# Convolution mixer and six-block MLP on eight cores: the turns of A's mix and B's q moved inside convolution pieces, two loads to ACT's queue, eps to DVE, one split to POOL

## The chip, the cores and the metric

The kernel runs on the 8 NeuronCores of one Trainium2 chip. Every core runs the same program on its own data, without talking to the others. The time is the device time of the slowest core in microseconds (us). The profile pages are of one profiled execution and show the slowest core of it, core 2, unless said otherwise.

## What is computed

The input x has the shape (8, 256, 512), the context has the same. First a gated mixer runs, with one layer norm, and then six MLP blocks:

```python
x = x + tanh(g_xattn) * mixer(k=ctx, v=ctx, q=layernorm(x), ssm_kernel, D)
x = x + tanh(g_ffn) * ffn(layernorm(x), W1, B1, W2, B2, LN_G, LN_B)

# mixer, per head of 8 channels i, j, along the 512 positions l
kv = k[i] * v[j]                                  # all pairs of channels
y  = causal_convolution(kv, ssm_kernel) + kv * D
out[j] = sum_i(y[i, j] * q[i])

# ffn, six times (no norm behind the sixth)
x = gelu(x @ W1.T + b1) @ W2.T + b2 + x           # 512 -> 2048 -> 512
x = layernorm(x) * g + b
```

## The kernel before, in words

A core holds four heads of eight channels for all batches, which is 256 rows of 512, as two row tiles of 128: A and B. The engines are PE (TensorE), DVE (VectorE), ACT (ScalarE), POOL (GpSimd) and SP (SyncE, which here only issues DMAs). Each engine's program is written out by hand in its own block, and it runs strictly in that order; semaphores tie the engines together.

**Mixer.** PE turns the context of a tile (`turn_context`), ACT spreads it into `cT`, and DVE and POOL multiply pairs of channels (`near_pairs`, `far_pairs`). The convolution is a matmul of a Toeplitz block of taps (`lags`, one 128 x 512 tile per head, read from `taps` with a shift of one element per partition) by the pairs (`conv(T, h, lt)`, line L551, 128 x 288 each). `conv(T, h, 0)` has one matmul, 1 has two, 2 has three and 3 has four. There are eight units, numbered 4T + 2h + piece: the first piece of a head is lt 0 and 3, the second lt 1 and 2, so that each unit has five matmuls. A is units 0 to 3, B is units 4 to 7; the fourth piece is unit 3, the sixth unit 5. Before a head's first matmul, DVE has to add the skip term into its lags (`add_skip`, L961), which needs the lags' DMA and ACT's `anti_skip`; and ACT's `anti_skip` needs PE's `spread_row`, which needs the two tiny `row` DMAs. `keep_warm(n)` is n matmuls of the identity into a bank that nobody reads (L641).

In parallel, DVE takes the statistics of x (`first_stats`, the first thing in its program), the first norm is worked out by DVE and POOL, ACT writes the normalised `qn`, PE turns it (`turn_q`, L523) and ACT spreads it into `qT` (L696). Then DVE multiplies each finished unit by q (`products`, L983 to L995), and the eight terms are added up by POOL for the even units (`add_up`, L868, L870, L388) and by DVE for the odd ones (`add_up`, L1005, L1007, L388) into `mixT`. PE turns the mix back (`turn_out`, L563), DVE adds it to x (`add_mix`, L1015) and runs the norm in front of the MLP (`norm`, L1029 to L1040), and PE turns the result (`turn`, L575).

**Norm.** DVE makes mean and variance; POOL adds eps (L859) and raises to -0.5 (L860, `variance_power`); DVE polishes the power with one step of Newton and writes `xn` (L1040). Within the norm of A in front of the MLP DVE puts the first half of unit 4's products while POOL works.

**MLP.** The weights come over SP's DMA queue in pieces of 128 x 1024 (`w_raw`, 512 KB), and each is used either as it is in fp32 (`up` and `down_plain`, L597 and L618) or as three products with a high and a low part (L609 to L611, L634 to L636). ACT makes the high part (`split_hi`, L737), and DVE the low part (`split_lo`, L403) as `w_raw - w_hi`. Semaphores `w_hi_ready` and `w_lo_ready` count them in one fixed order. SP issues the first eight weight pieces at once; those that go into the memory freed by the mixer wait for `y1_ready`, that is for `add_mix` of both tiles, and later ones wait for the pieces that they replace.

The order of PE around the change, the last part of the mixer, is written out in the block `tensor`:

```python
conv(A, 1, 1)
conv(A, 1, 2)
turn_q(B)
conv(B, 0, 0)
...
conv(B, 0, 2)
turn_out(A)
conv(B, 1, 0)
conv(B, 1, 3)
keep_warm(4)
turn(0, A)
```

Of the kernel before, what the change touches and what calls it, by code (L numbers as in the profile page):

```python
# [35 lines left out]
def mixer_mlp_kernel(nc, x, ctx_in, gates, taps, skip, w1, w2, bias1, bias2, gamma, beta, gamma_cols, beta_cols, out):  # L36
# [68 lines left out]
    def units(L):  # L105
        return [(t, who) for what, t, who in steps(L) if what == "up"]
# [46 lines left out]
    for item in EARLY_SPLITS[:2] + [s for L in range(NL) for t, who in units(L) for s in lo_behind(L, t, who)]:  # L153
        lo_no[item] = len(lo_no) + 1
# [41 lines left out]
    with ExitStack() as ctx:  # L196
# [155 lines left out]
        w_lo_ready = sem("w_lo_ready")  # L352
        fin_ready = sem("fin_ready")
# [10 lines left out]
        def norm_no(L, X):  # L364
            return 2 * L + X + 1
# [40 lines left out]
        def wait_split(eng, item):  # L406
            eng.wait_ge(w_lo_ready, lo_no[item])

        def hidden_lo(eng, L, t, who):
# [6 lines left out]
            else:  # L416
                full = ps[:, h_bank(n), 2 * P:2 * P + wide]
            eng.tensor_tensor(h_lo[:, t, c], full, h_hi[:, t, c].bitcast(F32), ALU.subtract  # L418
                              ).then_inc(h_ready[lo_engine(L, t, who)], 1)

# [4 lines left out]
        def _(sp):  # L425
# [38 lines left out]
            def load_lags(h):  # L464

                sp.dma_start(lags[:, h, :], bass.AP(tensor=taps.tensor, offset=h * taps.shape[1] + 1,
                                                    ap=[[1, P], [1, D]])).then_inc(dma_lags[h], 16)

            sp.dma_start(ca[:, A, :], ctx_in[A]).then_inc(dma_c[A], 16)
            sp.dma_start(y1[:, A, :], x[A]).then_inc(dma_x[A], 16)  # L470
            load_lags(0)
            sp.dma_start(y1[:, B, :], x[B]).then_inc(dma_x[B], 16)
            load_lags(1)
            sp.dma_start(ca[:, B, :], ctx_in[B]).then_inc(dma_c[B], 16)
            load_lags(2)
            load_lags(3)
# [32 lines left out]
        def _(pe):  # L509
# [144 lines left out]
            keep_warm(10)  # L654
# [7 lines left out]
            conv(A, 1, 1)  # L662
            conv(A, 1, 2)
            turn_q(B)
            conv(B, 0, 0)
            conv(B, 0, 3)
            conv(B, 0, 1)
            conv(B, 0, 2)
            turn_out(A)
            conv(B, 1, 0)  # L670
            conv(B, 1, 3)
            keep_warm(4)
# [18 lines left out]
        def _(act):  # L691
# [87 lines left out]
            def spread_gate_and_skip():  # L779
# [5 lines left out]
                for h in range(HEADS):  # L785
                    act.activation(anti_skip[:, h, :], anti[:], ACT.Identity, scale=gate_skip[:, 2 + h:3 + h]
                                   ).then_inc(anti_skip_ready, 1)
                    if h == 0:
                        squares(A, 1)

            act.dma_start(row[:, 0:2], bass.AP(tensor=gates.tensor, offset=0, ap=[[0, 1], [1, 2]])
                          ).then_inc(dma_row, 16)
            act.dma_start(row[:, 2:2 + HEADS], bass.AP(tensor=skip.tensor, offset=0, ap=[[0, 1], [1, HEADS]])
                          ).then_inc(dma_row, 16)
            act.wait_ge(const_ready, 1)
# [39 lines left out]
        def _(pool):  # L835
# [20 lines left out]
            def variance_power(L, X):  # L856

                pool.wait_ge(stats2, norm_no(L, X))
                link(pool.tensor_scalar(var_eps[:], mv2[:, 1:2], EPS, None, ALU.add))  # L859
                pool.tensor_tensor(ln2[:, 0:1], var_eps[:], half_power[:], ALU.pow).then_inc(power_ready, 1)  # L860

            def add_up(unit):
# [8 lines left out]
                last_sum(pool, unit, halves).then_inc(terms_summed["pool"], 1)  # L871

# [54 lines left out]
            add_up(4)  # L927
            add_up(6)
# [17 lines left out]
        def _(dve):  # L946
# [71 lines left out]
            def norm(L, X, meanwhile=None):  # L1018
# [11 lines left out]
                dve.bn_aggr(mv2[:], st2[:]).then_inc(stats2, 1)  # L1030
                mean = mv2[:, 0:1]
                power, half, tmp, rstd = [ln2[:, i:i + 1] for i in range(4)]
                dve.wait_ge(stats2, norm_no(L, X))
                link(dve.tensor_scalar(half, mv2[:, 1:2], EPS, -0.5, ALU.add, ALU.mult))
# [64 lines left out]
            split_lo(dve, EARLY_SPLITS[0])  # L1099
# [88 lines left out]
```

## Time and profile before

| what | us |
|---|---|
| median of 3 runs | 342.79 |
| lowest and highest of them | 325.41 and 342.86 |
| profiled execution, device time | 324.71 |
| its span on the slowest core (core 2) | 322.8 |
| its spans on the eight cores | 319.9 to 322.8 |
| busy on core 2: PE, DVE, ACT, POOL | 314.0, 221.1, 192.1, 122.1 |

A span runs from the first to the last instruction of a core. The device time of the profiled execution lies 1.91 us above the span of its slowest core. In the timelines a row is a run of like instructions: its start, how long it lasted, engine, line, operation and operands, and in brackets how long the engine had stood idle in front of it and what ended that. A matmul of fp32 operands is counted there as two.

### The profile page before, as it was taken

To read this page: it belongs to the slowest core of one execution; us is meant where nothing else is said; L and a number is where in the kernel's file an instruction comes from. 1 tells how busy PE (TensorE), PEld (TensorE's weight loads), DVE (VectorE), ACT (ScalarE), POOL (GpSimd) and SP (SyncE) were. 2 spreads that over 40 slices of the span, in tenths; PEclk is the share of its full clock that TensorE was granted. 3 is DMA by queue.
4 is the path that set the end of the run, shared out by engine and by line. 5 is a ranking of instruction groups with operands and counts; after the bars stand their busy time and mean duration, and the time that the engine had idled before them with its cause. 6 is when DMAs were issued, how large, how long until landed. Compare 5 with 4: busy or idle time off the path is not lost.

```text
span 322.8 us, 5638 instructions; the slowest of 8 cores (319.9 to 322.8 us)
## 1 busy us (share of the span) xinstructions
PE 314.0 (97%) x2006; PEld 277.4 (86%) x2006; DVE 221.1 (68%) x424; ACT 192.1 (60%) x373; POOL 122.1 (38%) x185
## 2 busy tenths in 40 slices
PE   7989999997999999999999999999999999999996
PEld 7867869996889998899998899998899988899984
DVE  2996978756669964679863679754599645699521
ACT  4453227856279972379871499761599840799420
POOL 2493660000398000596001594003692003899100
PEclk9999999999999999999999999999999999999999
DMA  6993049999628999238999059996079893060001
GB/s 150 301 264 110 0 76 266 251 344 297 232 50 191 260 280 255 109 106 142 314 278 286 18 143 193 255 317 233 3 178 268 297 259 140 14 186 2 0 2 65
DMA packets 18176, 57.59 MB, mean 178 GB/s; under 512 B 2404, under 2 KB 2660, under 8 KB 18148
## 3 DMA queue, kind: packets, MB, share of 16 engines
q1 hardware_dynamic: 18000, 57.09, 63.0%
q8 instruction: 17, 0.28, 0.3%
q14 instruction: 11, 0.09, 0.2%
q10 hardware_dynamic: 148, 0.13, 0.1%
HBM read 56.69 MB, written 0.52 MB: 177 GB/s over the span
## 4 chain that ended last, share of the span: by engine, by line
PE 89%; DMA 5%; DVE 3%; ACT 1%; issue 0%; POOL 0%; DVEq 0%; POOLq 0%
PE ps L634 13%; PE ps L636 13%; PE ps L635 13%; PE ps L597 11%; PE ps L609 9%; PE ps L611 9%; PE ps L610 9%; DMA w_raw<-w 5%; PE ps L551 5%; PE ps L641 2%; PE ps L575 2%; PE ps L618 2%; DVE w_lo_a L403 1%; DVE h_lo L418 0%; DVE w_lo L403 0%
## 5 line engine op out<-in xcount | busy, mean ns | idle before, releaser
L609 PE MATMUL ps<-xT_hi,w_hi 128*128 128x256 f32 x300 | 83.2, 277 | 0.0
L611 PE MATMUL ps<-xT_hi,w_lo 128*128 128x256 f32 x300 | 83.2, 277 | 0.0
L610 PE MATMUL ps<-xT_lo,w_hi 128*128 128x256 f32 x300 | 83.1, 277 | 0.0
L757 ACT ACTIVATE h_hi<-ps,b 128x256 fp32r<-128x256 f32 (+1 forms) x111 | 49.4, 445 | 43.8 <-PE ps L611 32.9
L859 POOL TENSOR_SCALAR var_eps<-mv 128x1 f32<-128x1 f32 x12 | 2.6, 217 | 158.0 <-DVE mv L1030 158.0
L609 PEld LDWEIGHTS ps<-xT_hi,w_hi 128*128 128x128 f32 x300 | 56.3, 188 | 3.4
L610 PEld LDWEIGHTS ps<-xT_lo,w_hi 128*128 128x128 f32 x300 | 56.4, 188 | 2.9
L418 DVE TENSOR_TENSOR h_lo<-ps,h_hi 128x256 fp32r<-128x256 f32 (+1 forms) x101 | 38.5, 384 | 29.3 <-ACT ps L758 29.1
L611 PEld LDWEIGHTS ps<-xT_hi,w_lo 128*128 128x128 f32 x300 | 56.3, 188 | 0.0
L758 ACT ACTIVATE ps<-ps,b 128x256 f32<-128x256 f32 (+1 forms) x101 | 42.9, 425 | 0.0
L634 PE MATMUL ps<-w_hi_b,h_hi 128*128 128x512 f32 x96 | 38.2, 398 | 1.9 <-DVE h_lo L418 1.9
L636 PE MATMUL ps<-w_hi_b,h_lo 128*128 128x512 f32 x96 | 37.8, 394 | 0.0
L635 PE MATMUL ps<-w_lo_b,h_hi 128*128 128x512 f32 x96 | 37.6, 392 | 0.0
L634 PE MATMUL ps<-w_hi_a,h_hi 128*128 128x512 f32 x90 | 37.3, 414 | 0.0
L403 DVE TENSOR_TENSOR w_lo<-w_raw,w_hi 128x1024 fp32r<-128x1024 f32 x26 | 32.6, 1253 | 5.5 <-ACT w_hi L737 5.4
L635 PE MATMUL ps<-w_lo_a,h_hi 128*128 128x512 f32 x90 | 35.6, 396 | 0.0
L636 PE MATMUL ps<-w_hi_a,h_lo 128*128 128x512 f32 x90 | 35.4, 393 | 0.0
L890 POOL TENSOR_TENSOR base<-base,vec_both 128x128 f32<-128x128 f32 x40 | 34.2, 885 | 0.8
L770 ACT ACTIVATE xT_full<-ps,b_cols,g_cols 128x128 f32<-128x128 f32 x20 | 8.1, 454 | 43.7 <-PE ps L575 43.7
L597 PEld LDWEIGHTS ps<-xT_full,w_raw 128*128 128x128 f32 x240 | 28.4, 192 | 2.9 <-issue 2.3
L403 DVE TENSOR_TENSOR w_lo_a<-w_raw,w_hi_a 128x1024 fp32r<-128x1024 f32 x20 | 25.5, 1277 | 7.0 <-ACT w_hi_a L737 6.5
L884 POOL TENSOR_TENSOR base<-xn,vec_both 128x128 f32<-128x128 f32 x40 | 29.3, 762 | 0.1
(104 smaller groups left out, 552.5 us busy)
## 6 DMA issues: line engine op xcount, KB each, us to landing
w_raw<-w SPq DMA_DIRECT2D x71, 512.0 KB, 13.8
w_raw_late<-w SPq DMA_DIRECT2D x25, 512.0 KB, 11.1
vec_b<-bias SPq DMA_DIRECT2D x6, 256.0 KB, 12.5
vec_both<-gamma SPq DMA_DIRECT2D x5, 256.0 KB, 10.1
vec_both<-beta SPq DMA_DIRECT2D x5, 256.0 KB, 10.0
lags<-taps SPq DMA_DIRECT2D x4, 256.0 KB, 8.9
ca<-ctx_in SPq DMA_DIRECT2D x2, 256.0 KB, 6.1
y<-x SPq DMA_DIRECT2D x2, 256.0 KB, 5.9
```

The costliest lines, as they stand in the source:

```text
L403: eng.tensor_tensor(flat(lo), flat(raw), flat(hi).bitcast(F32), ALU.subtract).then_inc(w_lo_ready, 1)
L418: eng.tensor_tensor(h_lo[:, t, c], full, h_hi[:, t, c].bitcast(F32), ALU.subtract).then_inc(h_ready[lo_engine(L, t, who)], 1)
L597: last = pe.matmul(ps[:, bank, 0:P], raw_pair("w1", L, t // 2)[:, t % 2, c * P:(c + 1) * P], xT_full[:, c, cols(who)], start=(c == 0), sto ...
L609: pe.matmul(acc_h, hi, xT_hi[:, c, :], start=(c == 0), stop=False)
L610: pe.matmul(acc_h, hi, xT_lo[:, c, :], start=False, stop=False)
L611: last = pe.matmul(acc_h, lo, xT_hi[:, c, :], start=False, stop=(c == LC - 1))
L634: pe.matmul(acc, h_hi[:, t, rows], hi, start=(t == 0), stop=False)
L635: pe.matmul(acc, h_hi[:, t, rows], lo, start=False, stop=False)
L636: pe.matmul(acc, h_lo[:, t, rows], hi, start=False, stop=(t == NH - 1)).then_inc(down_done, 1)
L757: act.activation(h_hi[:, t, c], source, ACT.Gelu, bias=bias)
L758: act.activation(into, source, ACT.Gelu, bias=bias).then_inc(gelu_done, 1)
L890: last = pool.tensor_tensor(into, into, vec_beta[:, part], ALU.add)
```

## The change

Six edits, and nothing else:

1. `turn_q(B)` stands ahead of `conv(A, 1, 2)`, the second half of the fourth piece, and no longer behind it.
2. `turn_out(A)` stands ahead of `conv(B, 0, 2)`, the second half of the sixth piece, and no longer behind it.
3. The second warm-up block has 7 matmuls for 10, and the `keep_warm(4)` in front of `turn(0, A)` is gone.
4. The lags of heads 0 and 1 are issued on ACT's queue, head 0 ahead of the two `row` loads and head 1 behind them. SP's queue keeps the rest in its order.
5. In each of the twelve norms DVE adds eps to the variance (one more instruction on DVE in front of the semaphore `stats2`), and POOL only raises it to -0.5. DVE's `half` is made of the sum.
6. The low part of the first `w2` pair is made by POOL, in four parts of 256 columns between `add_up(4)` and `add_up(6)`, under a semaphore of its own. Before, DVE made it in one instruction between `add_up(7)` and `add_mix(B)`.

```diff
@@ wait_split
-            eng.wait_ge(w_lo_ready, lo_no[item])
+            if item == EARLY_SPLITS[0]:
+                eng.wait_ge(first_lo_ready, 1)
+            else:
+                eng.wait_ge(w_lo_ready, lo_no[item])
@@ sync
             sp.dma_start(ca[:, A, :], ctx_in[A]).then_inc(dma_c[A], 16)
             sp.dma_start(y1[:, A, :], x[A]).then_inc(dma_x[A], 16)
-            load_lags(0)
             sp.dma_start(y1[:, B, :], x[B]).then_inc(dma_x[B], 16)
-            load_lags(1)
             sp.dma_start(ca[:, B, :], ctx_in[B]).then_inc(dma_c[B], 16)
@@ tensor
             spread_row()
-            keep_warm(10)
+            keep_warm(7)
...
             conv(A, 1, 1)
+            turn_q(B)
             conv(A, 1, 2)
-            turn_q(B)
             conv(B, 0, 0)
             conv(B, 0, 3)
             conv(B, 0, 1)
+            turn_out(A)
             conv(B, 0, 2)
-            turn_out(A)
             conv(B, 1, 0)
             conv(B, 1, 3)
-            keep_warm(4)
             turn(0, A)
@@ scalar
+            load_lags(act, 0)
...
+            load_lags(act, 1)
             act.wait_ge(const_ready, 1)
@@ gpsimd, variance_power
-                link(pool.tensor_scalar(var_eps[:], mv2[:, 1:2], EPS, None, ALU.add))
@@ gpsimd, new
+            def first_split_lo():
+
+                item = EARLY_SPLITS[0]
+                pool.wait_ge(w_hi_ready, hi_no[item])
+                raw, hi, lo = [flat(view) for view in split_views(item)]
+                for c in range(LC):
+                    part = slice(c * D // 2, (c + 1) * D // 2)
+                    last = pool.tensor_tensor(lo[:, part], raw[:, part], hi[:, part].bitcast(F32), ALU.subtract)
+                last.then_inc(first_lo_ready, 1)
@@ gpsimd, order
             add_up(4)
+            first_split_lo()
             add_up(6)
@@ vector, norm
-                dve.bn_aggr(mv2[:], st2[:]).then_inc(stats2, 1)
+                link(dve.bn_aggr(mv2[:], st2[:]))
...
+                dve.tensor_scalar(var_eps[:], mv2[:, 1:2], EPS, None, ALU.add).then_inc(stats2, 1)
                 dve.wait_ge(stats2, norm_no(L, X))
-                link(dve.tensor_scalar(half, mv2[:, 1:2], EPS, -0.5, ALU.add, ALU.mult))
+                link(dve.tensor_scalar(half, var_eps[:], -0.5, None, ALU.mult))
@@ vector, order
             add_up(7)
-            split_lo(dve, EARLY_SPLITS[0])
             add_mix(B)
```

PE's order from the first convolution matmuls to the turn of A's normalised rows, before. The rows with `qn` are `turn_q`, the one with `mixT` is `turn_out(A)`, the one with `xn` is `turn(0, A)`, and L641 is `keep_warm`:

```order
L641 MATMUL ps<-ident 128x128 x10
L551 MATMUL ps<-pairs,lags 128x288 x4
L523 MATMUL ps<-ident,qn 128x128 x4
L551 MATMUL ps<-pairs,lags 128x288 x6
L515 MATMUL ps<-ident,ca 128x128 x4
L551 MATMUL ps<-pairs,lags 128x288 x10
L523 MATMUL ps<-ident,qn 128x128 x4
L551 MATMUL ps<-pairs,lags 128x288 x10
L563 MATMUL ps<-ident,mixT 128x128 x4
L551 MATMUL ps<-pairs,lags 128x288 x5
L641 MATMUL ps<-ident 128x128 x4
L575 MATMUL ps<-ident,xn 128x128 x4
```

The same stretch of PE now:

```order
L643 MATMUL ps<-ident 128x128 x7
L553 MATMUL ps<-pairs,lags 128x288 x4
L525 MATMUL ps<-ident,qn 128x128 x4
L553 MATMUL ps<-pairs,lags 128x288 x6
L517 MATMUL ps<-ident,ca 128x128 x4
L553 MATMUL ps<-pairs,lags 128x288 x7
L525 MATMUL ps<-ident,qn 128x128 x4
L553 MATMUL ps<-pairs,lags 128x288 x10
L565 MATMUL ps<-ident,mixT 128x128 x4
L553 MATMUL ps<-pairs,lags 128x288 x8
L577 MATMUL ps<-ident,xn 128x128 x4
```

Both turns have moved three convolution matmuls forward: 10, 10 and 5 around them have become 7, 10 and 8.

POOL between the norm power of A and that of B, before:

```order
L859 TENSOR_SCALAR var_eps<-mv 128x1
L860 TENSOR_TENSOR ln<-var_eps,half_power 128x1
L868 TENSOR_TENSOR halves<-prod 128x512
L870 TENSOR_TENSOR halves<-halves 128x256
L388 TENSOR_TENSOR mixT<-halves 128x2x64
L868 TENSOR_TENSOR halves<-prod 128x512
L870 TENSOR_TENSOR halves<-halves 128x256
L388 TENSOR_TENSOR mixT<-halves 128x2x64
L859 TENSOR_SCALAR var_eps<-mv 128x1
L860 TENSOR_TENSOR ln<-var_eps,half_power 128x1
```

The same stretch of POOL now, in the new line numbers:

```order
L862 TENSOR_TENSOR ln<-var_eps,half_power 128x1
L870 TENSOR_TENSOR halves<-prod 128x512
L872 TENSOR_TENSOR halves<-halves 128x256
L389 TENSOR_TENSOR mixT<-halves 128x2x64
L882 TENSOR_TENSOR w_lo_a<-w_raw,w_hi_a 128x256 x4
L870 TENSOR_TENSOR halves<-prod 128x512
L872 TENSOR_TENSOR halves<-halves 128x256
L389 TENSOR_TENSOR mixT<-halves 128x2x64
L862 TENSOR_TENSOR ln<-var_eps,half_power 128x1
```

The four parts of the split stand between the sums of unit 4 and of unit 6, and the additions of eps are gone.

The head of ACT's program now (`row` are the gates and the skip factors):

```order
L427 DMA lags<-taps 128x512
L793 DMA row<-gates 1x2
L795 DMA row<-skip 1x4
L427 DMA lags<-taps 128x512
L799 ACT_TABLE_LOAD
L799 ACTIVATE table_first<-half_power 128x1
```

Before, it began with the two `row` loads; both loads of lags have come in around them.

## Rows read from the trace of the kernel before

**Rows 1.** the page, part 1: busy us, share of the span, instructions

```profile
PE 314.0 (97%) x2006; PEld 277.4 (86%) x2006; DVE 221.1 (68%) x424; ACT 192.1 (60%) x373; POOL 122.1 (38%) x185
```

**Rows 2.** all cores: span and mean granted TensorE clock

```profile
core 0: 321.9 us, clock 0.999
...
core 2: 322.8 us, clock 0.998
...
core 6: 319.9 us, clock 1.000
```

**Rows 3.** timeline of PE, core 2: start us, us busy

```profile
5.48 3.59 PE L641 MATMUL ps<-ident 128*128 128x128 f32 x20
...
19.49 0.60 PE L523 MATMUL ps<-ident,qn 128*128 128x128 f32 x4
...
21.14 5.09 PE L551 MATMUL ps<-pairs,lags 128*128 128x288 f32 x20 [1.05 <-ACT qT L696]
...
26.07 0.60 PE L563 MATMUL ps<-ident,mixT 128*128 128x128 f32 x4
...
28.93 1.05 PE L641 MATMUL ps<-ident 128*128 128x128 f32 x8
...
30.78 0.66 PE L575 MATMUL ps<-ident,xn 128*128 128x128 f32 x4 [0.79 <-DVE xn L1040]
...
40.60 0.63 PE L563 MATMUL ps<-ident,mixT 128*128 128x128 f32 x4 [0.31 <-issue]
```

**Rows 4.** the same, core 1: the second warm-up block

```profile
5.29 2.50 PE L641 MATMUL ps<-ident 128*128 128x128 f32 x20
```

**Rows 5.** timeline of DVE, core 2

```profile
5.61 0.69 DVE L951 BATCH_NORM_STATS2 st<-y 128x6 f32<-128x512 f32 x1 [5.61 <-DMA y<-x]
...
8.02 0.29 DVE L961 TENSOR_TENSOR lags<-anti_skip,lags 128x128 f32<-128x128 f32 x1 [0.77 <-DMA lags<-taps]
...
23.33 0.49 DVE L388 TENSOR_TENSOR mixT<-vec_both 128x128 f32<-128x128 f32 x1
...
26.77 0.75 DVE L1015 SCALAR_TENSOR_TENSOR y<-ps,gate_tanh,y 128x512 f32<-128x512 f32 x1 [2.95 <-PE ps L563]
...
28.50 0.15 DVE L1034 TENSOR_SCALAR ln<-mv 128x1 f32<-128x1 f32 x1
...
40.20 0.29 DVE L388 TENSOR_TENSOR mixT<-vec_both 128x128 f32<-128x128 f32 x1
...
40.41 1.22 DVE L403 TENSOR_TENSOR w_lo_a<-w_raw,w_hi_a 128x1024 fp32r<-128x1024 f32 x1
```

**Rows 6.** windows, core 2: busy per engine, clock, DMA share, GB/s

```profile
3.00:4.00 1.00, 1.00 (x7) 1.00 (x7) 0.00 (x0) 0.04 (x1) 0.00 (x0) 1.00 0.96 191
```

**Rows 7.** timeline of SP's queue, core 2; then time to landing of the lags

```profile
1.16 0.42 SPq L470 DMA_DIRECT2D y<-x  x1
...
DMA to landing us min/median/max: 6.4/8.9/9.8
```

**Rows 8.** timeline of POOL, core 2

```profile
28.56 0.22 POOL L859 TENSOR_SCALAR var_eps<-mv 128x1 f32<-128x1 f32 x1 [3.00 <-DVE mv L1030]
...
33.75 0.78 POOL L388 TENSOR_TENSOR mixT<-halves 128x128 f32<-128x128 f32 x1
...
36.95 1.27 POOL L868 TENSOR_TENSOR halves<-prod 128x512 f32<-128x512 f32 x1 [2.41 <-DVE prod L995]
...
38.30 0.73 POOL L870 TENSOR_TENSOR halves<-halves 128x256 f32<-128x256 f32 x1
...
39.11 0.78 POOL L388 TENSOR_TENSOR mixT<-halves 128x128 f32<-128x128 f32 x1
```

**Rows 9.** line L882 (POOL, 128 columns): min, median, max of one

```profile
L882 POOL TENSOR_TENSOR base<-xn,vec_b x8: 452/454/1432, 44.2 to 48.8; 128x128 f32<-128x128 f32 x8
```

**Rows 10.** timelines of ACT and PE at the one late wait, core 2

```profile
71.62 1.06 ACT L737 ACTIVATE w_hi_a<-w_raw 128x1024 fp32r<-128x1024 f32 x1 [3.18 <-DMA w_raw<-w]
...
74.42 0.47 PE L634 MATMUL ps<-w_hi_b,h_hi 128*128 128x512 f32 x1 [1.86 <-DVE h_lo L418]
```

More of the change, by code:

```diff
@@ L152, in mixer_mlp_kernel @@
     w1_items = [s for s in hi_no if s[0] == "w1"]
-    for item in EARLY_SPLITS[:2] + [s for L in range(NL) for t, who in units(L) for s in lo_behind(L, t, who)]:
+    for item in EARLY_SPLITS[1:2] + [s for L in range(NL) for t, who in units(L) for s in lo_behind(L, t, who)]:
         lo_no[item] = len(lo_no) + 1
@@ L352, in mixer_mlp_kernel @@
         w_lo_ready = sem("w_lo_ready")
+        first_lo_ready = sem("first_lo_ready")
         fin_ready = sem("fin_ready")
@@ L419, in hidden_lo, with load_lags @@
                               ).then_inc(h_ready[lo_engine(L, t, who)], 1)
+        def load_lags(eng, h):
+            eng.dma_start(lags[:, h, :], bass.AP(tensor=taps.tensor, offset=h * taps.shape[1] + 1,
+                                                 ap=[[1, P], [1, D]])).then_inc(dma_lags[h], 16)
         block = ctx.enter_context(nc.Block())
@@ L462, in load_vectors @@
                 sp.dma_start(vec_b2[:], across(bias2, L)).then_inc(dma_vec, 16)
-            def load_lags(h):
-                sp.dma_start(lags[:, h, :], bass.AP(tensor=taps.tensor, offset=h * taps.shape[1] + 1,
-                                                    ap=[[1, P], [1, D]])).then_inc(dma_lags[h], 16)
             sp.dma_start(ca[:, A, :], ctx_in[A]).then_inc(dma_c[A], 16)
             sp.dma_start(y1[:, A, :], x[A]).then_inc(dma_x[A], 16)
-            load_lags(0)
             sp.dma_start(y1[:, B, :], x[B]).then_inc(dma_x[B], 16)
-            load_lags(1)
             sp.dma_start(ca[:, B, :], ctx_in[B]).then_inc(dma_c[B], 16)
-            load_lags(2)
-            load_lags(3)
+            load_lags(sp, 2)
+            load_lags(sp, 3)
             load_w2(0, 0, 1)
```

## Prediction

> **What bounds the kernel now.** I read the page first, then the cores, then PE's timeline, then those of DVE, POOL and the queues. PE is busy for 314.0 us of the 322.8 us span of the slowest core [rows 1, 2]. Only the 8.8 us in which PE stands still, and the filler that it runs, can be won. On core 2 the early idle pieces are 1.05 us ahead of B's first convolution, 0.79 us ahead of the turn of A's normalised rows and 0.31 us ahead of the turn of B's mix [rows 3]; later there is one of 1.86 us, where ACT has waited 3.18 us for a weight piece [rows 10]. All of the change, apart from eps, lies in the first 41 us, so the question is how much earlier PE passes the turn of B's mix, which stood at 40.60 [rows 3], and what is kept of that.
>
> Who sets the pace there? From 8.02, where it has waited 0.77 us for lags, DVE works almost without a gap until its sum of unit 3 ends at 23.33 + 0.49 = 23.82; then it stands still for 2.95 us until PE has turned A's mix [rows 5]. That turn starts at 26.07 [rows 3], 2.25 us after the sum that it needs. This is the slack the change goes for: PE comes late to the turn because it is behind the wait of 1.05 us and behind three convolution matmuls. After the turn DVE is again the pace: it runs from 26.77 to 40.20 + 0.29 = 40.49 without a gap that a row shows, and PE's turn of B's mix starts 0.11 us behind that [rows 3, 5].
>
> **The sum, part by part (core 2, profiled execution).**
>
> *The two turns.* One turn and five matmuls of 288 columns last 28.93 - 26.07 = 2.86 us. Eight records of the identity last about 1 us [rows 3], so four of a turn are about 0.45, and a matmul is (2.86 - 0.45) / 5 = 0.48 us. With q of B turned three matmuls (1.45 us) ahead, ACT's spreading (about 1.5 us from the turn's start at 19.49 to the matmul at 21.14, [rows 3]) lies beside them and the wait of 1.05 goes. A's mix is three matmuls earlier too. PE alone would reach that turn at 26.07 - 1.05 - 1.45 = 23.57. DVE's sum ends at 23.82, and 0.11 on top is 23.93. So DVE is late next: the turn starts 26.07 - 23.93 = 2.14 us earlier, if DVE's stretch before it does not move. The three matmuls behind each turn are not lost, they run while DVE adds A's mix and normalises.
>
> *The start of DVE's stretch.* It starts with x of A landing at 5.61, and 1.64 us of work later (8.02 - 0.77 - 5.61) DVE is ready to add the skip; the lags came 0.77 us later [rows 5]. On ACT's queue, issued first, lags of head 0 are no longer last. But they now move beside the context of A, ahead of x. One tile of 256 KB at 191 GB/s, with the DMA engines 0.96 busy [rows 6], is 1.37 us. Bounds: x still lands at 5.61, which wins 0.77; or x comes two tiles later, at 8.35, and DVE adds the skip at 9.99, which loses 1.97. I take x at 6.0, near the first end, as x is still second in SP's queue and was issued at 1.16 [rows 7]: DVE is ready at 7.64, a gain of 0.38. Head 1's lags, the gates and the skip factors come behind head 0's. They were on time before; the skip factors have until PE's second warm-up at 5.48 [rows 3], and a delay of theirs below about 1.5 us falls beside DVE's first 1.64 us.
>
> The Trainium skill ("DMA: Bandwidth & Descriptors", section "Queues, rings and completion order") says that each DMA engine takes turns between the queues it has work for, a packet at a time. By that rule two queues halve each other, and x would land at least one tile late, at 6.98; DVE would then add the skip at 8.62 and not at 7.64, which is 0.98 us off my sum. No row of before has two loaded queues, so it stands as a rival below.
>
> *Filler.* Three warm-up matmuls less are 3/10 of 3.59 us, 1.08 us on core 2, and 3/10 of 2.50, 0.75 us, on core 1 [rows 3, 4]. Rows 1 give a granted clock of 0.998 and above, the upper level of 2.4 GHz, yet the same block takes 44% longer on one core; the clock comes up late on some cores. The next matmul needs the lags, so it is DVE that counts and I put this at 0, except on a core whose clock comes up so late that PE is behind DVE. The other four (1.05 us, [rows 3]) stood in front of a wait of 0.79, so 0 as well. That wait stays: PE now gets to the turn of A's rows 0.45 + 8 x 0.48 = 4.3 us behind the start of the mix's turn, and the rows are ready 30.78 - 26.07 = 4.71 us behind it [rows 3]. PE idles 0.4 to 0.6 us there in place of filler and 0.79.
>
> *eps.* DVE gets one instruction more of 0.15 us [rows 5], about 0.20 with its link; POOL loses one of 0.22, about 0.30 with the gap. In the first norm DVE's products cover POOL, so DVE's 0.20 counts: +0.20. In the other eleven POOL is waited for and the chain gets 0.1 shorter, but PE has no wait at a norm after 41 us: 0.
>
> *The split on POOL.* It leaves DVE's path in front of the mix of B, which is 1.14 us, but PE's turn of the mix was already there, so add_mix(B) gains only some 0.25 us (the split ended at about 41.55, and 40.60 + (26.77 - 26.07) = 41.30) [rows 3, 5]. On POOL, the sum of unit 4 ends at 33.75 + 0.78 = 34.53. Four parts of 256 columns at 0.73, as the row of 256 columns at 38.30 has, are 2.92: POOL is free at 37.45 instead of 36.95, and its sum of unit 6, which lasted 39.11 + 0.78 - 36.95 = 2.94, ends at 40.39 against DVE's 40.49 [rows 5, 8]. So the cover is 0.1 us thick. Bounds: 0, or each part as slow as L882's slowest, 1.43 us for 128 columns [rows 9], at twice the columns 2.86, which is 4 x 2.86 - 2.92 = 8.5 us more. The median of L882, 0.45, is the nearer row, as in this stretch DVE multiplies out of PSUM. I take +0.4.
>
> The Trainium skill ("SBUF — State Buffer", section "SBUF: two separate sides") says that a DVE instruction with two SBUF inputs and a GpSimd one lock each other out for the whole instruction. Its rule would make the last sums of both engines, both from SBUF, take turns, where now they overlap only in part; by it the turn of B's mix is up to the 1.27 us of L868 [rows 8] later. The row of L882 (454 against 1432 ns) agrees that something of this kind happens.
>
> *The late wait.* The loads behind it start with add_mix(B), which moves with PE's turn and 0.25 us more. So of the 1.86 us [rows 10] 0.25 goes.
>
> Sum: -2.14 - 0.38 + 0.20 + 0.4 - 0.25 = -2.17 us. The span of core 2 becomes 322.8 - 2.2 = 320.6, and with the 1.91 us around it 322.5 us. Core 0 [rows 2] is 0.9 us behind core 2 in span and gains at least as much, so it stays behind. The profiled execution took 324.71, close to the lowest of the runs shown, 325.41; the other two took 342.8, so the median is 18 us above. The sum is about the first kind. Nothing in the change decides which of the two a run falls into; in one of the second kind the same 2.2 us would leave about 340.6. I keep that in the outer range and not in the forecast.
>
> **Rivals.**
>
> *The late wait is the bound.* If the weight piece at 71.62 lands when it did, because the DMA engines and not SP's start limit it, PE meets it 2.2 us earlier and waits as much longer: 324.6. For it: the 3.18 us that ACT waits [rows 10]. Against: the loads start earlier by as much.
>
> *Two queues share evenly.* x lands a tile to two late, at 7 to 8.35. DVE adds the skip at 8.6 to 10.0, and the sum loses 1.0 to 2.35 of its 2.17: 323.5 to 324.9. For it: the engines are already 0.96 busy [rows 6]. Against: the load of x is issued before head 1's lags.
>
> *All covers hold.* No wait on POOL, x at 5.61, and the late wait gone. Of its remaining 1.61 us I count 1.2, since another core is then the slowest: 322.5 - 0.4 - 0.4 - 1.2 = 320.5. Against: it needs three things at once.
>
> *Slower: the split on POOL becomes the bound.* Place: between the sums of units 4 and 6. Price: each 0.1 us by which a part exceeds 0.75 moves the turn of B's mix by 0.4 us. The gain without this term is 2.57 us, and the cover is 2.92 + 0.1, so it decides from (2.57 + 3.02) / 4 = 1.4 us a part. At 2.0 us a part, between the two bounds, the end is at 324.71 - 2.57 + (8.0 - 3.02) = 327.1; at 2.86 it is 330.6. For it: L882's slowest. Against: L868 and L870 keep their length beside DVE's products [rows 8].
>
> **How the numbers follow.** Forecast 0.58; the late wait 0.13; shared queues 0.14; all covers hold 0.09; slower by the split 0.06. Its own range is 320.5 to 325.0. The outer range is 320.3 to 341.0, as two of three runs shown lie 18 us higher and a median may do so again. A measurement of this kernel tells about 2%, which is 6.5 us, from no change. For faster by that, nearly all of PE's 8.8 us would have to go: 0.05. Slower by that (331.2) needs the split above its bound of 2.86 us a part, or several losses at once: 0.03. Within 2%: 0.92.
>
> **What would show it.** Right: no wait ahead of B's first convolution; the turn of A's mix at about 23.6 and waiting a few tenths on DVE's sum; DVE's 2.95 us gone; the turn of B's mix at about 38.7; four parts of 0.7 to 0.9 us on POOL. Wrong: x of A landing after 7; POOL's sum ending last ahead of B's mix by more than 0.5 us; a late wait that has grown by 2 us.

## The result and the profile after

| what | before | after |
|---|---|---|
| median of 13 runs each, us | 342.52 | 325.92 |
| lowest, us | 323.82 | 325.47 |
| profiled execution, us | 324.71 | 325.92 |
| its spans on the eight cores | 319.9 to 322.8 | 321.1 to 323.9 |

The ratio of like runs is 1.0041 with an interval of 1.0024 to 1.0059: the changed kernel is slower by 0.4%, some 1.3 us, a change of under 2%, but its whole interval lies above 1. (The two medians can't be compared: seven of the thirteen runs of before fell among the slow ones near 342.5, where some cores have a lower granted clock, none of the changed kernel did, and this ratio and all below leave such runs out.) I had forecast 322.5, a gain of 0.7%.

The spans first; core 2 is now the fastest and core 3 the slowest, and core 3 was among the fastest before:

```profile
core 2: 321.1 us, clock 1.000
...
core 3: 323.9 us, clock 1.000
```

PE's timeline of core 3 after the change, which answers to [rows 3] (start us, us busy, and in brackets the idle time ahead and its end):

```profile
1.69 2.50 PE L643 MATMUL ps<-ident 128*128 128x128 f32 x10 [1.69 <-POOL ident L928]
...
7.58 1.12 PE L517 MATMUL ps<-ident,ca 128*128 128x128 f32 x4 [3.40 <-DMA ca<-ctx_in]
...
9.15 3.35 PE L643 MATMUL ps<-ident 128*128 128x128 f32 x14
...
12.29 3.10 PE L553 MATMUL ps<-pairs,lags 128*128 128x288 f32 x8
...
22.42 0.60 PE L525 MATMUL ps<-ident,qn 128*128 128x128 f32 x4
...
22.85 5.22 PE L553 MATMUL ps<-pairs,lags 128*128 128x288 f32 x20
...
28.33 0.63 PE L565 MATMUL ps<-ident,mixT 128*128 128x128 f32 x4 [0.25 <-DVE mixT L389]
...
33.24 0.66 PE L577 MATMUL ps<-ident,xn 128*128 128x128 f32 x4 [0.41 <-DVE xn L1054]
...
43.57 0.63 PE L565 MATMUL ps<-ident,mixT 128*128 128x128 f32 x4 [0.83 <-POOL mixT L389]
```

PE stands still for 3.40 us until A's context has landed, at 7.58. In before this wait does not exist: the eight cores start these transposes at 3.97 to 4.16, and now at 5.45 to 7.58. The warm-up of 7 matmuls then takes 3.35 us, which is 0.48 each, and the first four matmuls of the convolution 3.10 us. PE still has the pace of its first microseconds, when five matmuls took 2.50 us, and has not come up to the 0.25 us a matmul that core 1 had in its second warm-up before [rows 4]. On all eight cores these 7 matmuls take 2.99 to 3.36 us. DVE has added the skip by 10.69 + 0.28 = 10.97, but PE, behind its warm-up, starts the convolution only at 12.29. The waits that the change went for are as forecast: no wait ahead of B's first matmul at 22.85, 0.25 us ahead of the turn of A's mix, 0.41 ahead of the turn of A's rows. The wait ahead of the turn of B's mix has grown from 0.31 to 0.83 us.

DVE on the same core, which answers to [rows 5]:

```profile
9.13 0.69 DVE L964 BATCH_NORM_STATS2 st<-y 128x6 f32<-128x512 f32 x1 [9.13 <-DMA y<-x]
...
10.69 0.28 DVE L974 TENSOR_TENSOR lags<-anti_skip,lags 128x128 f32<-128x128 f32 x1
...
27.69 0.49 DVE L389 TENSOR_TENSOR mixT<-vec_both 128x128 f32<-128x128 f32 x1
...
29.05 0.75 DVE L1028 SCALAR_TENSOR_TENSOR y<-ps,gate_tanh,y 128x512 f32<-128x512 f32 x1 [0.87 <-PE ps L565]
...
30.78 0.15 DVE L1046 TENSOR_SCALAR var_eps<-mv 128x1 f32<-128x1 f32 x1
...
37.31 0.70 DVE L389 TENSOR_TENSOR mixT<-vec_both 128x128 f32<-128x128 f32 x1
...
41.48 1.07 DVE L1018 TENSOR_TENSOR vec_both<-prod 128x512 f32<-128x512 f32 x1
...
43.18 0.29 DVE L389 TENSOR_TENSOR mixT<-vec_both 128x128 f32<-128x128 f32 x1
```

x of A lands at 9.13. DVE adds the skip right behind its first work, at 10.69: the wait for lags is gone, since everything else is later than they are. The 2.95 us in front of the mix of A have shrunk to 0.87. The added instruction for eps is the one at 30.78. Two sums are longer than they were: L389 at 37.31 takes 0.70 us where unit 7's takes 0.29, and L1018 takes 1.07.

POOL, which answers to [rows 8]: the four parts of the split, and the end of its sum of unit 6.

```profile
36.96 3.01 POOL L882 TENSOR_TENSOR w_lo_a<-w_raw,w_hi_a 128x256 fp32r<-128x256 f32 x4
...
42.08 0.78 POOL L389 TENSOR_TENSOR mixT<-halves 128x128 f32<-128x128 f32 x1
```

Four parts in 3.01 us. POOL's sum ends at 42.86 and DVE's at 43.18 + 0.29 = 43.47, 0.10 us ahead of PE's turn at 43.57. The bracket in PE's row names POOL, but POOL had been done for 0.7 us: PE waits for both semaphores, and DVE came last.

Means over the eight cores put the loss in one place (each column is the mean start of that step; in the last, the mean span):

| kernel | context turned | x lands | first convolution | A's mix turned | B's mix turned | span |
|---|---|---|---|---|---|---|
| before | 4.02 | 4.82 | 8.67 | 25.94 | 40.46 | 320.9 |
| after | 6.14 | 8.36 | 11.07 | 26.62 | 41.87 | 322.2 |

The start loses 2.40 us. DVE's skip is only 1.91 us later (9.91 against 8.00 in the mean) although x is 3.53 us later, as the wait for lags is gone; the rest is PE's late warm-up. From the first convolution to the turn of A's mix 1.72 us are won (17.27 to 15.55); from there to the turn of B's mix 0.73 is lost (14.52 to 15.25).

### The profile page after: what moved, and what is told of

Same layout as the page of the kernel before. It is cut to its first block, busy times and chain, and to the rows that moved or that the text cites. A ratio compares the mean times of both kernels' runs of the same rounds, so it can differ in the third digit from the quotient of the medians.

```text
span 323.9 us, 5613 instructions; the slowest of 8 cores (321.1 to 323.9 us)
## 1 busy us (share of the span) xinstructions
PE 314.2 (97%) x1992; PEld 276.6 (85%) x1992; DVE 224.4 (69%) x435; ACT 192.2 (59%) x373; POOL 115.6 (36%) x177
## 4 chain that ended last, share of the span: by engine, by line
PE 89%; DVE 4%; POOL 2%; DMA 2%; issue 1%; DVEq 0%
PE ps L636 13%; PE ps L637 13%; PE ps L638 13%; PE ps L611 11%; PE ps L599 11%; PE ps L613 11%; PE ps L612 11%; DMA ca<-ctx_in 2%; PE ps L553 2%; PE ps L577 2%; PE ps L620 1%; PE ps L643 1%; DVE prod L1008 1%; DVE prod L996 1%; POOL halves L870 1%
## 5 line engine op out<-in xcount | busy, mean ns | idle before, releaser
L862 POOL TENSOR_TENSOR ln<-var_eps,half_power 128x1 f32<-128x1 f32 x12 | 6.6, 548 | 162.1 <-DVE var_eps L1046 162.1
L404 DVE TENSOR_TENSOR w_lo<-w_raw,w_hi 128x1024 fp32r<-128x1024 f32 x26 | 33.7, 1296 | 5.4 <-ACT w_hi L738 5.3
L599 PE MATMUL ps<-xT_full,w_raw 128*128 128x128 f32 x240 | 29.3, 277 | 0.0
L902 POOL TENSOR_TENSOR base<-base,vec_both 128x128 f32<-128x128 f32 x40 | 28.6, 744 | 0.8
```

Source lines behind the costliest of these rows:

```text
L404: eng.tensor_tensor(flat(lo), flat(raw), flat(hi).bitcast(F32), ALU.subtract).then_inc(w_lo_ready, 1)
L599: last = pe.matmul(ps[:, bank, 0:P], raw_pair("w1", L, t // 2)[:, t % 2, c * P:(c + 1) * P], xT_full[:, c, cols(who)], start=(c == 0), sto ...
```

## The experiments

Fifteen runs. The theory after the result: the two loads on ACT's queue hold up A's context and x, and this costs more than the turns win. The rival: the late start is something of those executions, and the loss is in POOL's split and DVE's extra instruction. Ratios are to the kernel before on the same chip, over like runs.

**one_queue**: undo the loads, keep all else.

```diff
             sp.dma_start(y1[:, A, :], x[A]).then_inc(dma_x[A], 16)
+            load_lags(sp, 0)
             sp.dma_start(y1[:, B, :], x[B]).then_inc(dma_x[B], 16)
+            load_lags(sp, 1)
...
-            load_lags(act, 0)
...
-            load_lags(act, 1)
```

> The changed kernel with the lags of heads 0 and 1 back on SP's queue in their old places; the other five edits stay. Theory (two loaded queues delay A's context and x, and this alone costs more than the rest wins): the first transposes of the context start at about 4.0 us and not at 5.5 to 7.6, the turn of A's mix at 23.5 to 24 us, the turn of B's mix at about 38.8, and the time is 2.5 to 3 us below the changed kernel and 1.5 to 2.5 us below the kernel before, ratio to before 0.993 to 0.996. Rival (the late context is something of those executions, and the loss comes from POOL's split and the added DVE instruction): the time stays at 1.004 of before.

Measured: 323.23 us, ratio 0.9956 (0.9927 to 0.9985). PE on its slowest core, 7:

```profile
3.98 1.06 PE L519 MATMUL ps<-ident,ca 128*128 128x128 f32 x4
...
9.27 2.21 PE L555 MATMUL ps<-pairs,lags 128*128 128x288 f32 x8 [0.93 <-DVE lags L974]
...
24.88 0.63 PE L567 MATMUL ps<-ident,mixT 128*128 128x128 f32 x4 [0.25 <-DVE mixT L389]
...
40.14 0.63 PE L567 MATMUL ps<-ident,mixT 128*128 128x128 f32 x4 [0.84 <-POOL mixT L389]
```

The context is on time at 3.98. Over the cores the turn of A's mix starts at 23.99 and that of B's at 39.26, 1.95 and 1.20 us ahead of before, and the mean span is 319.8. The theory holds. Against the changed kernel the turn of A's mix is 2.63 us earlier, and the traces split this in two: DVE's skip comes 1.95 us earlier (7.96 against 9.91), and from there to the first convolution matmul pass 0.50 us instead of 1.16.

**two_queues_only**: the kernel before with the two loads moved, nothing else.

> The kernel before with the two loads of lags moved to ACT's queue and nothing else. Theory: the context comes 1.5 to 3.5 us later on every core, the first convolution matmul moves from 8.0-10.0 to 10.5-13 us, nothing behind it wins this back, and the time is 2 to 3.5 us above before, ratio 1.007 to 1.011. Rival (the queues are harmless and the loss is elsewhere): ratio 1.000, within 0.002.

Measured: 327.89 us, ratio 1.0101 (1.0066 to 1.0135), with the first convolution at 11.2 to 13.4. PE on its slowest core, 1, waits like this:

```profile
6.69 1.12 PE L513 MATMUL ps<-ident,ca 128*128 128x128 f32 x4 [2.50 <-DMA ca<-ctx_in]
```

The edit alone costs 1.0%, and the rest of the change wins 0.4%. Both halves of the theory are shown. But the late DMAs are not all of it. The mean first convolution is 3.50 us later than in before (12.17 against 8.67), and DVE's skip only 1.64 (9.64 against 8.00): the other 1.86 us is PE, whose ten warm-up matmuls take 3.86 to 4.64 us here, and which is ready 2.2 us after DVE.

**lags_second**: one queue, but head 0's lags between the context and x.

```diff
             sp.dma_start(ca[:, A, :], ctx_in[A]).then_inc(dma_c[A], 16)
+            load_lags(sp, 0)
             sp.dma_start(y1[:, A, :], x[A]).then_inc(dma_x[A], 16)
```

> As one_queue, but SP issues the lags of head 0 between A's context and A's x: the order of bytes that two queues would give, in one queue. Theory (two queues side by side are what delays the context): the context is on time, first transposes at 4.0 us; x lands about 1.4 us later, at 5.7 to 7, and DVE adds the skip at 7.3 to 8.6, so that the time is that of one_queue within 0.5 us. Rival (lags beside the context in whatever queue delay it, since their rows are read with overlap): first transposes at 5 us or later, time 1.5 us or more above one_queue.

Measured: 326.50 us, ratio 1.0057 (1.0026 to 1.0088). The context was on time, as expected, but the time was not: x lands at 8.37 us in the mean, 3.62 us later than in one_queue, and not 1.4. PE and DVE on core 6:

```profile
4.12 0.94 PE L519 MATMUL ps<-ident,ca 128*128 128x128 f32 x4
...
10.45 3.14 PE L555 MATMUL ps<-pairs,lags 128*128 128x288 f32 x8 [3.32 <-DVE lags L974]
```

```profile
8.56 0.69 DVE L964 BATCH_NORM_STATS2 st<-y 128x6 f32<-128x512 f32 x1 [8.56 <-DMA y<-x]
```

That is as late as with two queues (8.36). So a tile of lags ahead of x is enough to make x as late as it is, without a second queue, and it takes 3.6 us for 256 KB. PE then waits 3.32 us for the skip, where it waited 0.93 in one_queue.

**second_plain_rows and second_same_row**: is it the way the lags are read? The edits of the one and of the other on lags_second:

```diff
+            if h == 0:
+                eng.dma_start(lags[:, h, :], ctx_in[B]).then_inc(dma_lags[h], 16)
+                return
```

```diff
+            if h == 0:
+                eng.dma_start(lags[:, h, :], bass.AP(tensor=taps.tensor, offset=0,
+                                                     ap=[[0, P], [1, D]])).then_inc(dma_lags[h], 16)
+                return
```

> As lags_second, but head 0's lags are filled from 128 separate rows of 2 KB (B's context), so the convolution of head 0 is not computed. In lags_second one tile of lags ahead of x moved x from 4.2-5.5 to 7.6-8.8 us, some 3.5 us for 256 KB. Theory A (reading the taps 128 times with a shift of one element is what is slow): x lands 1.0 to 1.5 us later than in one_queue, at 5.3 to 6.8, and the time is near one_queue's 323.2. Rival B (a third tile in the queue is slow, whatever is in it): x lands at 7.6 to 8.8 again and the time is near 326.5.

> As lags_second, but head 0's lags are filled with one and the same row of 2 KB, from the start of the tensor, in all partitions, so the convolution of head 0 is not computed. If the slow part is that all partitions read the same few KB of memory, x lands at 7.6 to 8.8 us as in lags_second. If it is the start of a row at any multiple of 4 bytes, x lands at 5.3 to 6.8.

Measured, one execution each: 323.39 and 325.69 us. x lands at 5.73 to 7.23 with plain rows, mean 6.55 (two cores beyond what I had put down), and at 6.69 to 8.97 with one row for all partitions, mean 7.91. DVE's first row on the slowest core of each:

```profile
6.54 0.69 DVE L967 BATCH_NORM_STATS2 st<-y 128x6 f32<-128x512 f32 x1 [6.54 <-DMA y<-x]
```

```profile
8.46 0.69 DVE L968 BATCH_NORM_STATS2 st<-y 128x6 f32<-128x512 f32 x1 [8.46 <-DMA y<-x]
```

A tile costs x 1.80 us when it is plain, 3.16 when all partitions read the same 2 KB, 3.62 with the overlapping rows of the taps. Theory A holds: it is the read of 128 rows out of 2.5 KB that is slow, and most of it is there without the odd starts. These are means over the eight cores of one trace each. What in the memory makes it slow was not tried.

**changed_plain_rows**: the two queues of the changed kernel, with plain rows in both lags.

> The changed kernel with its two queues, but the lags of heads 0 and 1 are filled from 128 separate rows of 2 KB (B's context), so their convolution is not computed. If the slow lags are what holds up A's context and x beside them, the first transposes start at 4.0 to 5.0 us on all cores, x lands at 5 to 6.5 and the time is 323 to 324. If two loaded queues by themselves delay the first, the transposes start at 5.5 to 7.6 and the time is near 326.

Measured, one execution: 326.92 us, which is no clear reading, as core 5 had a late wait of 1.84 us. The mean span is 320.8. Its early rows are plain: context turned at 4.04 to 6.58, mean 4.99, x at 6.45. Core 5:

```profile
5.28 1.11 PE L520 MATMUL ps<-ident,ca 128*128 128x128 f32 x4 [1.09 <-DMA ca<-ctx_in]
```

So neither expectation alone: of the 2.1 us by which the context is late in the changed kernel, 1.0 remains with plain rows beside it, and 1.1 is the slow read.

**x_beside_context**: x of A first on ACT's queue, plain beside plain.

```diff
-            sp.dma_start(y1[:, A, :], x[A]).then_inc(dma_x[A], 16)
...
+            act.dma_start(y1[:, A, :], x[A]).then_inc(dma_x[A], 16)
             act.dma_start(row[:, 0:2], bass.AP(tensor=gates.tensor, ...
```

> As one_queue, but x of A is issued on ACT's queue, first, beside A's context on SP's: two plain tiles side by side. If the engines only share their bandwidth evenly, the context lands up to one tile (1.4 to 1.8 us) later, and as it landed before 4.0 us with up to a us to spare, the first transposes start at 4.0 to 5.2 us; x lands at 4.2 to 5.5 as before, and the time is within 0.8 us of one_queue. If two loaded queues are slow in themselves, the transposes start at 5.5 us or later and the time is 1.5 us or more above one_queue.

Measured: 324.78, 326.14 and 326.90 us, no ratio; the kernel before had 323.73 and 324.28 on this chip. Context turned at 3.98 to 5.63, mean 4.58, x at 4.84, both as even sharing says. The time is not, for a reason I had not put down: the two tiny row loads stand behind x in ACT's queue. Core 0:

```profile
6.71 0.56 PE L650 MATMUL ps<-row,ones_row 1*128 1x6 f32 x2 [1.52 <-DMA row<-skip]
...
7.20 3.36 PE L644 MATMUL ps<-ident 128*128 128x128 f32 x14
```

PE waits for `row` until 6.71 and then runs its warm-up at 0.48 us a matmul, up to 10.35, though DVE had the lags ready at 8.3. In the changed kernel the same wait is 0.3 to 0.9 us on three cores.

**only_lags1**: head 0's lags back on SP's queue, head 1's left on ACT's behind the rows.

> The changed kernel with head 0's lags back in SP's queue and head 1's still on ACT's, behind the row loads. Theory (what hurts is a slow read side by side with A's context and x): head 1's lags start about 1.3 us later than head 0's did, so the context is mostly done (transposes at 4.0 to 4.6), but x is beside them and lands 0.5 to 2.5 us later than in one_queue, and so do head 0's lags behind it; the first convolution matmul is 1 to 2.5 us later than in one_queue and the time 1 to 2.5 us above it. Rival (only head 0's load, issued first, hurts): time as one_queue.

Measured: 324.76 us in the one execution in which all cores had a granted clock of 0.993 or more, against 323.73 and 324.28 for the kernel before on this chip; no ratio. The trace is of another execution. On its cores 4 to 7 the context is at 3.97 to 4.03 and x at 4.22 to 5.22, as in one_queue, so x was not later, against what I expected. The skip was added at 7.75 to 10.29 there, and at 6.84 to 9.08 on the same cores in one_queue: head 0's lags pay. The first load is the one that hurts the context and x; the second one costs the lags some 0.8 us (1.1 over all eight cores, 9.06 against 7.96).

**one_queue_dve_split**: the low part back on DVE.

```diff
             add_up(4)
-            first_split_lo()
             add_up(6)
...
             add_up(7)
+            split_lo(dve, EARLY_SPLITS[0])
             add_mix(B)
```

> The changed kernel with the loads back on SP's queue and the first low part back on DVE ahead of the mix of B: the turns, the filler and eps are left of the change. Theory (POOL's split makes its sum of unit 6 end last, 0.5 us behind DVE's): PE's wait at the turn of B's mix falls from 0.8 to 0.3 us, the turn starts 0.5 us earlier than in one_queue, and the time is 0.3 to 0.5 us lower, unless the later start of the weight loads (0.4 us more behind that turn) is met by the late wait. Rival (taking 1.1 us off DVE's path is worth more than POOL's wait costs): the time is 0.3 us or more above one_queue.

Measured: 324.00 us, ratio 0.9973 (0.9941 to 1.0005), not to be told from one_queue. The mixes' turns stand 14.74 us apart and not 15.27, as expected, but for another reason. DVE's 128-column sum of unit 5 and 512-column sum of unit 7, in one_queue (core 7) and here (core 7):

```profile
33.88 0.70 DVE L389 TENSOR_TENSOR mixT<-vec_both 128x128 f32<-128x128 f32 x1
...
38.05 1.07 DVE L1018 TENSOR_TENSOR vec_both<-prod 128x512 f32<-128x512 f32 x1
...
39.75 0.29 DVE L389 TENSOR_TENSOR mixT<-vec_both 128x128 f32<-128x128 f32 x1
```

```profile
32.42 0.29 DVE L389 TENSOR_TENSOR mixT<-vec_both 128x128 f32<-128x128 f32 x1
...
36.20 0.93 DVE L1014 TENSOR_TENSOR vec_both<-prod 128x512 f32<-128x512 f32 x1
```

And POOL in one_queue:

```profile
33.53 3.01 POOL L882 TENSOR_TENSOR w_lo_a<-w_raw,w_hi_a 128x256 fp32r<-128x256 f32 x4
...
38.65 0.78 POOL L389 TENSOR_TENSOR mixT<-halves 128x128 f32<-128x128 f32 x1
```

The first part of the split runs from 33.53 to about 34.27, and DVE's sum from 33.88 to 34.58: it does not get on until POOL's instruction has ended. That is 0.41 us, and the 1.07 against 0.93 is the rest. POOL's own sum ends at 39.43, 0.6 us ahead of DVE's 40.04. So the split costs by what it does to DVE, not by making POOL last. The Trainium skill ("SBUF — State Buffer", section "SBUF: two separate sides") states this rule, an exclusive lock for the whole instruction between a DVE instruction with two SBUF inputs and a GpSimd one; the trace agrees, at 0.70 against 0.29 us.

The 0.67 us that this kernel is ahead at the turn of B's mix do not arrive: four of its cores have the late wait, of 0.39, 0.87, 1.75 and 2.24 us, against one of 0.61 in one_queue, and the mean spans are 319.9 and 319.8. Over all executions of the two runs the cores at a granted clock of 0.99 or more agree as well, at a mean span of 319.7. Core 7:

```profile
72.19 0.47 PE L635 MATMUL ps<-w_hi_b,h_hi 128*128 128x512 f32 x1 [2.24 <-DVE h_lo L419]
```

**split_behind_sums**: the split behind POOL's sum of unit 6.

> As one_queue, but POOL makes the low part behind its sum of unit 6 and not ahead of it. Theory: PE's wait on POOL at the turn of B's mix goes (0.8 to 0.3 us), DVE adds the mix 0.67 us behind the turn's start as in one_queue, and the norm of B waits a few tenths for POOL, which PE does not see. The turn of B's mix comes 14.7 us behind that of A's instead of 15.2, and the time is 0.3 to 0.6 us below one_queue, ratio to before about 0.994. Rival (the late wait for weights takes it back): the early turns move as said, but the late wait shows on more cores and the time stays within 0.3 us of one_queue.

Measured: 323.22 us, ratio 0.9952 (0.9924 to 0.9980). The turns stand 15.14 us apart, not 14.7: my theory of a POOL that comes last fell here. DVE's 128-column sums of units 5 and 7 on core 5, the slowest:

```profile
33.45 0.29 DVE L389 TENSOR_TENSOR mixT<-vec_both 128x128 f32<-128x128 f32 x1
...
38.81 0.70 DVE L389 TENSOR_TENSOR mixT<-vec_both 128x128 f32<-128x128 f32 x1
```

The longer sum has moved from unit 5 to unit 7, under the split's new place.

**split_ahead_of_sums, split_ahead_again**: the split ahead of the sum of unit 4.

> As one_queue, but POOL makes the low part ahead of its sum of unit 4, where it stood idle for 2.5 us while DVE works out of PSUM. In one_queue the last 128-column sum of unit 5 on DVE took 0.70 us beside the first part of the split instead of 0.29 elsewhere, and a 512-column sum 1.07 instead of 0.95. Theory (a DVE sum of two SBUF tiles has to wait for the whole POOL instruction beside it, and this is the cost of the split, not POOL's own time): the 128-column sums of units 5 and 7 take 0.29 to 0.49, the turn of B's mix comes 14.7 to 14.9 us behind that of A's and not 15.2 to 15.3, and the time is 0.3 to 0.5 us below one_queue, ratio to before about 0.994. Rival (POOL's work in total is what counts): 15.2 again, time as one_queue.

> The kernel of split_ahead_of_sums again, since all runs of its chip had a lower clock. In that trace the two turns of the mix were 14.9 us apart on the cores of one die, with 0.84 us for the 256-column sum of unit 5 and 0.43 for the 128-column one, and 0.29 for unit 7's. Theory (DVE waits for whole POOL instructions): 14.9 us at full clock too, between the 15.2 of one_queue and the 14.7 of one_queue_dve_split, and a time 0.2 to 0.5 us below one_queue's, ratio to before 0.993 to 0.996. Rival: 15.2, ratio 0.996 or above.

Neither run has a ratio. Two cores of the second had a granted clock of 0.999 and more; there the turns stand 14.94 and 14.92 us apart, between the two others. DVE's 512-, 256- and 128-column sums of unit 5, and the last of unit 7, on core 4:

```profile
32.42 0.69 DVE L1018 TENSOR_TENSOR vec_both<-prod 128x512 f32<-128x512 f32 x1
...
33.14 0.84 DVE L1020 TENSOR_TENSOR vec_both<-vec_both 128x256 f32<-128x256 f32 x1
...
34.01 0.43 DVE L389 TENSOR_TENSOR mixT<-vec_both 128x128 f32<-128x128 f32 x1
...
39.51 0.29 DVE L389 TENSOR_TENSOR mixT<-vec_both 128x128 f32<-128x128 f32 x1
```

0.84 against 0.56 and 0.43 against 0.29, and 0.29 for unit 7: POOL's sum of unit 4, now half a us later, meets DVE's of unit 5. The 512-column sum, which takes 0.95 us in the other kernels beside POOL's last sum, takes 0.69 here, so the three sums together lose only 0.16 us, about what the turns show.

**turns_only, turns_only_again, turns_full_clock**: edits 1 to 3 alone, eps on POOL too.

```diff
-                link(dve.bn_aggr(mv2[:], st2[:]))
+                dve.bn_aggr(mv2[:], st2[:]).then_inc(stats2, 1)
...
-                dve.tensor_scalar(var_eps[:], mv2[:, 1:2], EPS, None, ALU.add).then_inc(stats2, 1)
```

> The kernel before with the two turns moved and the filler cut, and nothing else of the change (loads, eps and the low part as before). Theory (eps on DVE costs 0.2 us once and wins nothing, since PE waits at no later norm): the turn of A's rows comes 4.7 us behind the turn of A's mix (4.2 plus nothing in one_queue_dve_split's 4.2 less 0.2, so 4.0 behind the add of the mix), all else as one_queue_dve_split, time within 0.3 us of it, ratio to before 0.994 to 0.997. Rival (eps on POOL makes each norm 0.1 us slower and the eleven later norms show): the time is 0.5 us or more above one_queue_dve_split.

> The kernel of turns_only again at full clock. Theory: the turn of A's rows comes 4.0 us behind the add of A's mix (4.2 with eps on DVE), all later norms make no difference to PE, and the ratio to before is 0.994 to 0.997, as with eps on DVE. Rival (the shorter chain of the later norms counts): the ratio is 0.999 or more.

> The kernel of turns_only for a time at full clock. On undisturbed cores the two turns of the mix stood 14.56 us apart, against 15.3 in one_queue, and their spans were 317.2 to 319.7 us. Theory (the turns make the whole gain; eps and the split on POOL together cost 0.7 us of it in the mixer, which the late wait may cover up): ratio to before 0.992 to 0.997, at or below one_queue's 0.9956. Rival (eps or the split gain something later): ratio above 0.998.

No execution had all cores at the full clock, so there is no ratio. Six cores in the last trace had 0.999 or more, with spans of 317.7 to 319.0 us against 319.9 to 322.8 of before; six in that of turns_only_again had 317.2 to 319.7. Core 2 of the last, the turns of A's mix, of A's rows and of B's mix:

```profile
24.04 0.63 PE L564 MATMUL ps<-ident,mixT 128*128 128x128 f32 x4 [0.25 <-DVE mixT L389]
...
28.78 0.66 PE L576 MATMUL ps<-ident,xn 128*128 128x128 f32 x4 [0.23 <-DVE xn L1050]
...
38.60 0.63 PE L564 MATMUL ps<-ident,mixT 128*128 128x128 f32 x4 [0.32 <-issue]
```

The turn of A's rows stands 4.74 us behind the mix's, 4.92 with eps on DVE (24.88 to 29.80 in one_queue), and the turns of the mixes 14.56 instead of 14.74: eps costs its 0.2 us. The later norms return nothing: from the turn of B's mix to the end, the eleven of those twelve cores without a late wait take 280.0 to 280.3 us, mean 280.1, and the eight of the changed kernel, with eps on DVE and no late wait either, 280.2 to 280.4, mean 280.3. No core of one_queue_dve_split, which differs from turns_only in eps alone, is below 280.4. Over all executions of the last two runs, the cores at a granted clock of 0.99 or more (28 and 30 of them) have a mean span of 318.7 us, and those of before on the same chips 320.8: 2.1 us less, where one_queue is 1.2 us less (319.7 against 320.8). By the spans of single cores this is the best version; a time of the slowest of eight is not shown. Those that beat both kernels in time are one_queue and split_behind_sums.

## Why the prediction was wrong

**The start of DVE's stretch: this step failed.** I took x at 6.0 us, with 8.35 as the far end, and gave the context no price at all; the term was a gain of 0.38. x landed at 7.13 to 9.13, later than the 7 that I had named as a sign of being wrong on every core, and PE waited 1.3 to 3.4 us for the context. DVE's skip came 1.91 us later than before in the mean, which is my far bound of 1.97, and PE was later still: the first convolution lost 2.40 us. Two errors made it. The price of a tile of lags was read from the rate of a plain one, 1.37 us at 191 GB/s; put ahead of x it is 3.6 us. The rows of before could have told me [rows 5, 7]: the lags, issued 0.5 us behind x (at 1.63 on core 2), land 2.4 us behind it on core 2 (8.02 against 5.61), and up to 4.0 us on the others. And I asked only which load comes ahead of x in its queue, not which one now moves beside the context.

**The skill factors' slack.** "Below about 1.5 us falls beside DVE's first work" was true for DVE. It was not for PE, which stands in front of its warm-up until the rows are there: 0.3 to 0.9 us on three cores.

**Filler at nothing.** Near the truth with the loads on time. I had kept an exception for a core whose clock comes up so late that PE is behind DVE, and gave it no price; in the changed kernel it is the rule. PE had stood still for 1.3 to 3.4 us and ran the 7 matmuls at its first pace, 3.35 us on core 3, about as much as ten took on core 2 before. Against one_queue PE's late start costs 0.7 us in the mean. Ten matmuls would have cost some 1.4 us more there (3 x 0.48), an estimate, so with late loads the shorter filler won something. The granted clock reads 1.00 in both; the durations tell the two levels of 1.2 and 2.4 GHz apart, 0.48 against 0.25 us a matmul [rows 4].

**The turns.** Forecast -2.14 us for the turn of A's mix with DVE late next; one_queue shows -1.95 in the mean, with a wait of 0.25 us on DVE. Right in mechanism and near in size.

**eps.** Forecast +0.20 at the first norm and 0 behind it; measured 0.18, and about 0.2 more behind the turn of B's mix, at no wait that a row shows.

**The split.** Forecast +0.4 at the turn of B's mix with POOL last. The size was near, 0.53; the mechanism was not mine: POOL never ended last, DVE was held up. That is the rule of the Trainium skill that I had cited beside the sum, but at another place than I said: 0.41 of the 0.53 fell on the sum of unit 5, beside the first part of the split, and only the rest on the last sums.

**The late wait.** Forecast to shrink by 0.25 on core 2; it is gone. No core of the changed kernel, which is late, has one, and four cores of one_queue_dve_split have 0.4 to 2.2 us, which took back what that was ahead: on those my rival "the late wait is the bound" holds. That an early PE brings it is not shown. The kernels of turns_only are as early, and twelve of their cores had one wait of 0.52 us between them, though beside cores with a lower granted clock.

**Core 2, by luck.** The sum was made for core 2, and its span did fall, from 322.8 to 321.1, near the forecast 320.6. The terms did not do it: its turn of B's mix came at 40.75, not earlier than 40.60, and the 1.86 us of the late wait went. Core 3, without such a wait to lose, went from 320.0 to 323.9.

**The rival "two queues share evenly"** had the right place and a price of 323.5 to 324.9. Its far end, x at 8.35, is where x landed in the mean (8.36); it had no term for the context or for PE's slow warm-up behind it. The outcome, 325.9, lies inside the outer range that I gave for another reason and outside the forecast's own of 320.5 to 325.0.

## What to carry to other kernels

A load that is issued earlier takes its bandwidth from the loads beside it: price it by who lands later, for each of them, and price the tile by its own landing in the trace, not by the rate of others. A POOL instruction is not free because POOL is idle: put it where DVE reads PSUM (0.2 us instead of 0.5 here), in pieces no longer than DVE may wait. And price a filler at the pace that PE will have: behind an early wait its matmuls took 0.48 us and not 0.25, and PE instead of DVE was late.

## What the runs showed of the hardware

Reading 128 rows of 2 KB out of the same 2.5 KB of memory delays the next load by 3.62 us, the same 256 KB in separate rows by 1.80, and one common row by 3.16 (means over the cores of one trace each).

Two queues that both hold a tile share the engines: the context was turned 0.6 us later beside x, 1.0 beside two plain tiles, and 2.1 beside lags. In the changed kernel two windows of core 3 (PE, PEld, DVE, ACT, POOL busy, clock, DMA share, GB/s) show first many packets in flight and little moved, then almost nothing:

```profile
4.00:5.00 1.00, 0.19 (x1) 0.00 (x0) 0.00 (x0) 0.00 (x0) 0.00 (x0) 1.00 2.01 109
5.00:6.00 1.00, 0.00 (x0) 0.00 (x0) 0.00 (x0) 0.00 (x0) 0.00 (x0) 1.00 0.12 18
```

The Trainium skill ("DMA: Bandwidth & Descriptors", section "Queues, rings and completion order") has the engines take turns between queues packet by packet. The plain runs fit that, with at least 0.6 us for a tile that costs 1.8 (PE is not ready for the context before 3.98, which hides the rest), but do not show the turns themselves. Why only 18 GB/s moved at 5 to 6 us, with loads of both queues still outstanding, is open.
